# Routing the last two batches one at a time, second products in two banks, 71 tiles, and eight identity products moved ahead of the last stage

## What was changed

The last two batches form routing groups of their own. The assignment of the pair before them moves behind the scans, the first table's comparison moves into the loop, and the centring of the second expert weights moves behind the last assignment. Second products alternate between two banks from the start, one tile less is run, and the last stage's first eight identity products are issued behind the last tile, ahead of the barrier.

```diff
-    TILES = TOP * SLOTS + E
+    TILES = TOP * SLOTS + E - 1
...
+            GROUPS = [(b, b + 1) for b in range(0, NB - 2, 2)] + [(NB - 2,), (NB - 1,)]
+            PAIRS = NB // 2 - 1
+            ROUTED = len(GROUPS)
+
+            def group_of(b):
+                return b // 2 if b // 2 < PAIRS else PAIRS + b % 2
+
+            def cut_of(g):
+                first = GROUPS[g][0] % 2 * C
+                return slice(first, first + C * len(GROUPS[g]))
             B_X, B_G, B_L = (B_C0, B_C1), (B_K, B_D), (B_N, B_O)
-            ONE_BANK = 11
+            BIASES_AT = 10
+            FREE_AT = BIASES_AT - 2
             PARTS = ((0, FULL), (FULL, TILES))
 
             def bank_y(t):
-                return B_T if t >= ONE_BANK and t % 2 else B_W
+                return B_T if t % 2 else B_W
...
-                        if b == TAIL - 1:
-                            pe.wait_ge(s_slot, NB // 2 - 1)
...
-                            positions(NB // 2 - 2, e, B_T)
+                            pe.wait_ge(s_th, NB)
+                            positions(PAIRS - 1, B_C0)
...
-                        elif t < ONE_BANK:
-                            pe.wait_ge(m["m_yw"], t)
-                        elif t == ONE_BANK:
-                            pe.wait_ge(m["m_bias_s"], 2)
+                        elif t == 1:
+                            pe.wait_ge(s_slot, ROUTED)
                         else:
                             pe.wait_ge(m["m_yw"], t - 1)
+                        if t == BIASES_AT - 1:
+                            pe.wait_ge(m["m_bias_s"], 2)
...
+                    pe.wait_ge(s_scan, HD * NB)
+                    positions(PAIRS, B_D)
                     pe.wait_ge(s_w1, E)
                     pe.wait_ge(s_w1l, E)
                     first_product(0)
                     t_transposes(TAIL)
                     logits(TAIL, B_T)
                     first_product(1)
-                    positions(NB // 2 - 1, TAIL, B_T)
+                    pe.wait_ge(s_lgs, NB)
+                    positions(PAIRS + 1, B_T)
...
-                        if k == 10:
+                        if k == BIASES_AT:
                             biases(1)
+
+                    pe.wait_ge(m["m_lo"], TILES)
+                    pe.wait_ge(m["m_glu"], TILES)
+                    pe.wait_ge(m["m_u"], TILES)
+                    pe.wait_ge(m["m_yw"], TILES)
+                    for b in range(8):
+                        pe.matmul(bank[b][:], ident[:], u3(b * C, C), start=True, stop=False)
...
                     def choose(g):
...
+                        cut = cut_of(g)
+                        dve.wait_ge(s_lgs, GROUPS[g][-1] + 1)
+                        then(dve.tensor_reduce(m1[:, cut], lg[:, cut], AX.X, ALU.max))
...
+                        if k == TAIL - 1:
+                            full_tiles()
...
                     product(TAIL, 0)
                     scan(TAIL, 0)
                     scan(TAIL, 1)
-                    full_tiles()
-                    assign(NB // 2 - 2, B_T)
                     update(TAIL - 1)
                     product(TAIL, 1)
                     product(TAIL, 2)
                     product(TAIL, 3)
                     for v in range(2, HD):
                         scan(TAIL, v)
+                    assign(PAIRS - 1, B_C0)
                     take_logits(TAIL - 1, B_W)
                     first_table()
                     gate(TAIL)
-                    centre_experts()
-                    copy_biases(0)
+                    choose(PAIRS)
+                    mark(PAIRS)
                     update(TAIL)
                     rows_low(0)
+                    copy_biases(0)
+                    assign(PAIRS, B_D)
                     rows_low(1)
+                    take_logits(TAIL, B_T)
+                    choose(PAIRS + 1)
+                    mark(PAIRS + 1)
+                    assign(PAIRS + 1, B_T)
+                    centre_experts()
                     dve.wait_ge(m["m_bias_s"], 1)
                     lift(0)
-                    take_logits(TAIL, B_T)
-                    choose(NB // 2 - 1)
-                    mark(NB // 2 - 1)
-                    assign(NB // 2 - 1, B_T)
...
                     second_norm(TAIL)
+                    shares(PAIRS)
                     rows_high(0)
                     third_norm(TAIL)
                     rows_high(1)
                     third_deviations()
                     tokens(TAIL)
                     tokens_T(TAIL)
-                    shares(NB // 2 - 1)
+                    shares(PAIRS + 1)
...
-                    scatter(TAIL - 3, 0, 1)
                     shift(TAIL - 1)
-                    scatter(TAIL - 3, 1, 2)
                     for v in range(2, HD):
                         query_product(TAIL, v)
-                    scatter(TAIL - 3, 2, C)
+                    scatter(TAIL - 3)
                     scatter(TAIL - 2, 0, 2)
                     shift(TAIL)
                     scatter(TAIL - 2, 2, C)
...
-                    for q in range(RING):
-                        sp.wait_ge(m_out[q], landed(TILES - RING + q))
+                    for t in range(TILES - RING, TILES):
+                        sp.wait_ge(m_out[t % RING], landed(t))
...
-                    for b in range(8):
-                        own(b)
```

More of the change, by code:

```diff
@@ L372, in logits, with positions @@
                         last.then_inc(s_lg, 1)
-                    def positions(g, e, of):
+                    def positions(g, of):
+                        cut = cut_of(g)
+                        n = cut.stop - cut.start
                         pe.wait_ge(s_mask, g + 1)
-                        pe.wait_ge(s_lgs, e + 1)
-                        marks = flat(mask[:])
-                        to = of[:, POS:POS + CC * E]
+                        marks = flat(mask[:, cut])
+                        to = of[:, POS:POS + n * E]
                         pe.matmul(to, tri[:], marks, start=True, stop=True, skip_group_check=True)
-                        for c in range(1, CC):
-                            pe.matmul(to[:, c * E:], ones_b[:], marks[:, 0:(CC - c) * E],
+                        for c in range(1, n):
+                            pe.matmul(to[:, c * E:], ones_b[:], marks[:, 0:(n - c) * E],
                                       start=False, stop=True, skip_group_check=True)
-                        total = of[:, POS + CC * E:POS + (CC + 1) * E]
-                        for c in range(CC):
-                            last = pe.matmul(total, ones_b[:], mask[:, c], start=False, stop=True,
+                        total = of[:, POS + n * E:POS + (n + 1) * E]
+                        for c in range(n):
+                            last = pe.matmul(total, ones_b[:], marks[:, c * E:(c + 1) * E], start=False, stop=True,
                                              skip_group_check=True)
@@ L446, in _ @@
                         if k % 2 == 1 and k >= 3:
-                            positions((k - 3) // 2, e, B_W)
+                            pe.wait_ge(s_lgs, e + 1)
+                            positions((k - 3) // 2, B_W)
                         if valid(k):
@@ L469, in transposes @@
                         if t == 0:
-                            pe.wait_ge(s_th, NB)
+                            pe.wait_ge(s_slot, PAIRS)
                         elif t == 1:
@@ L495, in first_product @@
                         elif t == 1:
-                            pe.wait_ge(s_scan, HD * NB)
+                            pe.wait_ge(s_slot, PAIRS + 1)
                         else:
@@ L535, in biases @@
                         else:
-                            pe.wait_ge(s_slot, NB // 2)
+                            pe.wait_ge(m["m_yw"], FREE_AT)
                         for c in range(4):
@@ L644, in take_logits, with wide @@
                                           gb[:].unsqueeze(1).to_broadcast([P, C, E]), ALU.add).then_inc(s_lgs, 1)
-                    def wide(t):
-                        return t[:].unsqueeze(2).to_broadcast([P, CC, E])
+                    def wide(t, cut):
+                        return t[:, cut].unsqueeze(2).to_broadcast([P, cut.stop - cut.start, E])
                     links = 0
@@ L657, in choose @@
                     def choose(g):
[L658 to L663, removed]
@@ L664, in choose @@
-                        then(dve.scalar_tensor_tensor(lg2[:], one1[:], -3e38, lg[:], ALU.mult, ALU.add))
-                        then(dve.tensor_reduce(m2[:], lg2[:], AX.X, ALU.max))
+                        cut = cut_of(g)
+                        dve.wait_ge(s_lgs, GROUPS[g][-1] + 1)
+                        then(dve.tensor_reduce(m1[:, cut], lg[:, cut], AX.X, ALU.max))
+                        then(dve.tensor_tensor(eq[:, cut], lg[:, cut], wide(m1, cut), ALU.is_equal))
+                        then(dve.tensor_tensor(eq[:, cut], eq[:, cut], rank[:, cut], ALU.mult))
@@ L666, in choose @@
```

(59 more changed lines are left out.)

## The program it belongs to

```python
x = x + layernorm(attention(layernorm(x)))
t = rmsnorm(layernorm(x)) * norm_scale               # 8192 rows
logits = t @ gate_w + gate_b                         # 8 experts
top_v, top_i = jax.lax.top_k(logits, 2); probs = softmax(top_v)
for each expert e:                                   # weight 0 where e is not among a row's two
    h = swiglu(t @ mlp1_w[e] + mlp1_b[e]); y = h @ mlp2_w[e] + mlp2_b[e]
    acc += w[:, e] * y
out = x + layernorm(layernorm(x) + acc)
```

## Where the time went without the edit

| what | value |
|---|---|
| median of 3 runs | 714.24 us (713.0 to 714.88) |
| the profiled execution's own time | 714.34 us |
| its span in the trace, mean granted TensorE clock | 712.6 us, 0.946 |
| PE / DVE / ACT / POOL busy share | 88% / 78% / 74% / 66% |
| PE busy and granted clock, 440 to 460 us | 16.67 us of 20, 0.63 |
| the same, 460 to 480 us | 9.24 us of 20, 0.79 |
| the same, 480 to 500 us | 18.81 us of 20, 0.95 |
| the same, 500 to 520 us | 20.00 us of 20, 1.00 |
| DVE's centring of the second expert weights (L633 and L637) | 2.27 and 2.29 us, from 429.19 us |
| DVE's L760 and the assignment of batches 12 and 13 (L681 to L697) | 402.36 to 407.73 us |
| barrier and last stage | from about 669 us to 712.6 us |

### One profiled run, no edit

One profiled execution on the slowest core, in us unless ns is written; L12 is line 12 of the kernel. 1 busy time (PEld: TensorE's weight loads), 2 busy tenths in 40 slices (PEclk: granted clock), 3 DMA queues, 4 the chain that ended last, 5 costly groups with the idle time before them and its releaser, 6 DMA issues. The chain is left out here.

```text
span 712.6 us, 13172 instructions
## 1 busy us (share of the span) xinstructions
PE 629.8 (88%) x3412; PEld 399.2 (56%) x3412; DVE 552.5 (78%) x1182; ACT 528.2 (74%) x1410; POOL 470.9 (66%) x489
## 2 busy tenths in 40 slices
PE   6599999999999999999999566849999999999394
PEld 3244445454455445454544234637999999989232
DVE  6888799878978887898889875936788888878045
ACT  5658899889989888998899324525777778776167
POOL 5053455786876966876858684576777777777491
PEclk9799999999999999999999875779999999999798
DMA  7524762663464356336634613223333333332296
GB/s 259 173 72 109 174 170 62 145 153 71 119 149 110 87 131 157 91 94 149 150 84 109 149 45 105 84 75 90 92 102 93 108 95 94 97 87 74 66 389 253
DMA packets 60402, 87.55 MB, mean 123 GB/s; under 512 B 9946, under 2 KB 30085, under 8 KB 60332
## 3 DMA queue, kind: packets, MB, share of 16 engines
q1 hardware_dynamic: 51100, 69.77, 36.3%
q0 software_dynamic: 8704, 16.93, 8.5%
q10 hardware_dynamic: 528, 0.02, 0.0%
HBM read 25.70 MB, written 24.29 MB: 70 GB/s over the span
## 5 line engine op out<-in xcount | busy, mean ns | idle before, releaser
L1232 POOL TENSOR_TENSOR Sv<-Sv,qs 128x512 f32<-128x512 f32 x128 | 158.5, 1272 | 68.1 <-DVE Sv L592 65.8
L1325 POOL DMA_INDIRECT expert_results<-w x144 | 144.0, 1000 | 53.4 <-issue 45.6
L1240 POOL DMA_INDIRECT routed_rows<-tr,slot x128 | 125.5, 981 | 65.3 <-issue 35.3
L592 DVE TENSOR_TENSOR_SCAN Sv<-bank,kv 128x512 f32<-128x512 f32 x128 | 146.0, 1201 | 1.5
L338 PE MATMUL bank<-Sv,red 128*128 128x512 f32 x256 | 131.2, 620 | 15.2 <-POOL Sv L1232 14.6
L526 PE MATMUL bank<-w,kv 128*128 x576 | 89.3, 292 | 0.0
L486 PE MATMUL bank<-thi,w1hi 128*128 128x256 f16 x288 | 80.8, 281 | 3.9 <-DVE tlo L872 3.9
L488 PE MATMUL bank<-tlo,w1hi 128*128 128x256 f16 x288 | 80.9, 281 | 0.0
L487 PE MATMUL bank<-thi,w1lo 128*128 128x256 f16 x288 | 80.9, 281 | 0.0
L1156 ACT ACTIVATE thi<-bank,ns 128x256 f16<-128x256 f32 x72 | 34.1, 474 | 61.6 <-PE bank L476 59.9
L526 PEld LDWEIGHTS bank<-w,kv 128*128 128x128 f32 x576 | 76.9, 194 | 2.1
(11 more groups left out here) (223 smaller groups left out, 1288.8 us busy)
## 6 DMA issues: line engine op xcount, KB each, us to landing
kv<-vw SPq DMA_DIRECT2D x128, 256.0 KB, 5.7
w<-routed_rows SPq DMA_DIRECT2D x72, 130.0 KB
Y<-expert_results SPq DMA_DIRECT2D x16, 512.0 KB, 9.9
tr<-tr SPq DMA_DIRECT2D x16, 256.0 KB, 2.7
out_dram<-X SPq DMA_DIRECT2D x16, 256.0 KB, 4.0
expert_results<-w POOLq DMA_INDIRECT x144
routed_rows<-pad SPq DMA_DIRECT2D x16, 130.0 KB, 3.6
w<-in_L_ffn_mlp_w_dram SPq DMA_DIRECT2D x1, 2048.0 KB, 17.8
```

What stands on the lines that cost most here:

```text
L592: dve.tensor_tensor_scan(Sv[:, v], B_D[:], kv[:, v], 0.0, ALU.mult, ALU.add).then_inc(s_scan, 1)
L1232: pool.tensor_tensor(Sv[:, v], Sv[:, v], qs[:, b % 2], ALU.mult).then_inc(s_qS, 1)
L1240: pool.indirect_dma_start(rows, bass.IndirectOffsetOnAxis(ap=slot[:, g % 2, h * C + c, k:k + 1], axis=0), tr[:, r, c, k, :], None).then_in ...
L1325: pool.indirect_dma_start(results, bass.IndirectOffsetOnAxis(ap=G[:, t % DEPTH, h, P + 1:W].bitcast(I32), axis=0), yw[:, t % RING, h], Non ...
```

## Measured

Faster: a run takes 2.8% less time than it did.

The changed kernel takes 693.82 us (median of 4 runs, 693.51 to 695.21) against 713.79 us before on the same chip (median of 4). The ratio is 0.9723 with a 95% interval of 0.9704 to 0.9742, so 20.0 us are gone. The profiled execution took 693.68 us, its span is 691.9 us, its mean granted clock 0.955 (0.946 before).

The account below looks back on a forecast made before the run. The prediction took POOL's queue, not PE, to bound the kernel where the change acts. Its terms, 9 (wait) + 1.5 (restart) + 2.8 (tile) + 3 (last stage) = 16.3 us, gave 698 us, range 692 to 704.

Parts of the forecast that it names:

- The ninth tile's wait: Before the ninth tile: batch 14 routed singly frees POOL for results by about 460 us, gaining 9 of PE's 10.41 us wait.
- The vector order as a wash: DVE before the tile loop: last scans some 4 us earlier, but 4.6 us of centring ahead of the loop; no gain counted.
- The restart at a lower clock: PE after the ninth tile's wait: reduced clock, 0.79 granted in its window; about 1.5 us of that goes.
- One tile less: Tile loop: one tile fewer saves its steady pace, (651.73 - 643.45) / 3 = 2.8 us.
- The two banks from the start add little: Second products in the tile loop: alternating banks from the start add little because those waits were short; no separate time counted.
- The last stage: Eight identity products moved into POOL's drain before the barrier free about 3.5 us ahead of the first square; 3 us counted.
- the allowance for the clock: Last stage: PE now idles ahead of it, so its clock may start low; about 3.5 us freed, counted as 3 us.

## Review

### Why the prediction was right, and where its terms were off

The forecast was 698 us with a range of 692 to 704, by a sum of 16.3 us; measured were 693.82 us and 20.0 us. The main cause was named rightly: **the kernel was held up where POOL's queue, full of row scatters, kept the first results from landing, and with them the load of the ninth tile.** Batch 14, routed alone, has its slot numbers 12.8 us ahead of batch 15's, so POOL scatters it without a pause. With the two batches routed together again and all else of the change kept, POOL idled 6.70 us for the joint numbers, PE's wait at the ninth tile rose from 1.42 to 5.74 us, and the kernel took 701.41 us: 7.6 of the 20.0 us. In all eight kernels traced (before, after, and six with parts of the change put back), ACT's first pass over the ninth tile followed POOL's first result by 6.3 to 7.7 us, while that result moved between 459.9 and 471.7 us.

Point by point:

- *The ninth tile's wait: 9 us gained by routing the last batches singly.* The step from the eighth to the ninth tile shrank from 14.07 to 5.18 us, by 8.9. The number is right, but the separate routing is only about half of it: with joint routing put back the step is 9.79 us, so 4.6 us are its own. Some 3.9 us were gone already in the kernel that kept only the tile less, the later centring of the expert weights and POOL's new order of scatters (10.22 us): there the eighth tile starts 3.2 us later than before, which turns wait into delay and gains no time. The new order of vector work leaves the step alone (9.87 us with it and joint routing put back, 9.79 us with joint routing alone); it brings POOL's first result and the tile loop forward together.
- *The vector order as a wash: some 4 us of earlier scans against 4.6 us of centring ahead of the tile loop.* For the start of the loop this held: the fifth tile started 0.9 us later than before. In time it did not. With DVE's comparison for the tile table and the slot numbers of batches 12 and 13 put back ahead of batch 14's update, the kernel took 698.07 us, 4.25 more than the changed kernel. The centring cost nothing that showed: with the four other parts put back and the centring left late, the ninth tile started 0.7 us before that of the kernel before, and the kernel was 2.9 us faster, about the price of the tile less. The two do not cancel because later scans hold up POOL's queue, while the centring only holds up a tile loop that waits for POOL at the ninth tile anyway. The centring was not moved alone in the changed kernel, where that wait is down to 1.42 us.
- *What these two terms came to.* Joint routing and the old vector order put back together cost 11.1 us, where the forecast had 9 + 1.5 for the wait and its restart and nothing for the order. That the sum agrees is in part luck: the routing was counted too high (7.6 us with its restart) and the order too low.
- *The restart at a lower clock, 1.5 us.* With joint routing put back, PE ran behind its wait of 5.74 us at a granted clock of 0.50 (474 to 476 us), and the ninth tile took 4.43 us instead of 2.65, 1.8 us more; the changed kernel has 1.00 from 468 to 478 us. This agrees with the Trainium skill, "TensorE: Matmul & The Clock Gate", section "HAM oscillation — how this bites in real kernels", which tells of slow restarts behind DMA waits. The size is right, though the 0.79 from which the forecast took it is the mean of a window that is mostly the wait; from 478 to 482.5 us the kernel before was granted 0.56.
- *One tile less, 2.8 us.* The steady pace is 2.64 us; the three tiles taken for the forecast held one that came late. Close enough.
- *"The two banks from the start add little, since those waits were short."* This step failed, by size. With one bank put back for the first eleven tiles the kernel took 696.93 us: 3.1 us. Those tiles ran at 3.15 us instead of 2.64, because the second product had to wait for ACT's weighting of the tile before, which stands behind two other ACT passes. The list of waits showed 1.4 us for it, 0.24 a time, since the modelled end of the matmul before hides part of the rest. The spacing of one operation from tile to tile in the timeline showed all of it, and could have been read beforehand: mostly 2.97 to 3.16 us ahead of tile 14, 2.64 behind it.
- *The last stage, 3 us.* The identity products put back behind the barrier cost 3.6 us, of which 2.46 lie between the loads' issue and the first square. Right, and so was the allowance for the clock: from 659.5 to 664 us of the changed kernel PE, idle for some 9 us before, was granted 0.52.

The mis-sized term that shows in the total is thus the banks (about 3 us, taken as almost none); it is most of the 3.7 us between the forecast sum and the result. The vector order was mis-sized too (4.25 us, taken as none), but the routing, counted too high, covered it. Put back one at a time, the four parts cost 7.6, 4.25, 3.1 and 3.6 us, 18.5 in sum; all four together cost 16.65, and the tile with the remains 2.9. Of the overlap of some 2 us, 0.7 lies between the routing and the order; the rest was not taken apart. Nor was the 2.4 us by which tiles 14 to 70 ran more evenly in the profile after: single executions of the experiments lie between the two kernels there, so it may be chance.

### What to carry to other kernels

When an engine waits for data, follow the wait back through the queue that must send first, and ask what stands ahead of it there: an in-order queue of scatters turns the slowest batch's numbers into a delay of everything behind. Splitting the last group, so that the queue always has work whose inputs exist, is worth the extra instructions on an engine that has slack. Do not set one delay off against another before asking which of them reaches that queue: a delay that falls into a wait costs nothing as long as the wait covers it. And read the price of a short recurring wait from the spacing of one operation per iteration, not from the list of waits.

### What the runs showed of the hardware

The vector comparison of 128x256 with two operands in SBUF took 0.42 us beside POOL's DMA issues, but 2.86 to 2.90 us in the four kernels where two POOL products of 128x512 ran: it ended 0.3 us after POOL's second product. The Trainium skill, "SBUF — State Buffer", section "Who interferes with whom", states that a vector instruction with two SBUF inputs contends with a GpSimd instruction that reads SBUF; the trace agrees with 2.4 us. It also states that the order of issue decides who blocks; here the vector instruction's record begins 0.07 to 0.12 us before POOL's and yet it waited, so the order of the records does not tell who wins.

POOL sends a tile's two results at 1.29 us each when nothing else holds it, 2.58 us a tile, where PE's steady pace is 2.64. In the changed kernel its 142 results start between 461.59 and 650.07 us. Up to 610 us it has small gaps; then it stands 2.16 us for no reason that the profile names, and from 613.13 us it runs to its end without a gap, 7.7 us behind the end of ACT's last weighting (643.33). POOL is now as near to being the bound of the tile loop as PE is.
